# Causal attention's last group in halves, row 0 of the last stage centred by GpSimd and rounded first, weight clips at other places

**Profile.** The page is one execution under the profiler, slowest core; times in us unless marked ns, Lnnn a source line. Parts: engine busy times, 40 slices in busy tenths (PEclk is TensorE's granted clock), DMA queues, the critical chain, the costliest instruction groups (busy, mean ns, idle before and its releaser), DMA issues.

```text
span 230.7 us, 5811 instructions; the slowest of 8 cores (229.1 to 230.7 us)
## 1 busy us (share of the span) xinstructions
PE 203.7 (88%) x2329; PEld 173.2 (75%) x2329; DVE 162.6 (70%) x395; ACT 131.5 (57%) x275; POOL 114.5 (50%) x138
## 2 busy tenths in 40 slices
PE   0075799899999999999999999999989998999992
PEld 0072489886979999999998977666679987898351
DVE  0798999665654677745556797998775685579991
ACT  2198660362626666546654737778758707766542
POOL 1378101299460059978972154999710049703500
PEclk9999999999999999999999999999999999999999
DMA  6999999999821004764000195000011000000001
GB/s 154 303 341 327 330 341 311 360 318 326 259 72 72 0 3 136 198 212 139 0 3 0 31 297 163 1 3 0 3 3 6 0 0 3 3 1 7 0 0 45
DMA packets 11738, 27.52 MB, mean 119 GB/s; under 512 B 4094, under 2 KB 5246, under 8 KB 10688
## 3 DMA queue, kind: packets, MB, share of 16 engines
q1 hardware_dynamic: 11472, 26.33, 36.6%
q0 software_dynamic: 240, 0.83, 1.2%
HBM read 26.86 MB, written 0.26 MB: 118 GB/s over the span
## 4 chain that ended last, share of the span: by engine, by line
PE 59%; DVE 22%; POOL 7%; ACT 4%; issue 4%; DMA 3%; DVEq 0%; POOLq 0%; ACTq 0%
PE moe_ps_g L1464 8%; PE moe_ps_u L1464 7%; PE moe_ps_y L1487 6%; PE causal_ps_s L2187 3%; PE ca_ps_s L1879 3%; DMA wkv_xs<-in_x_all 3%; PE ca_ps_o L1892 3%; PE ret_ps_bank L197 2%; POOL experts_low L894 2%; PE ca_ps_m L1859 2%; PE ca_ps_q L1906 2%; PE causal_ps_p L2195 2%; POOL experts_low L1334 2%; PE swi_ps_y L1487 2%; DVE wkv_xs L543 1%
## 5 line engine op out<-in xcount | busy, mean ns | idle before, releaser
L1334 POOL TENSOR_TENSOR experts_low<-ahead_moe_raw,experts_high 128x768 fp32r<-128x768 f32 x18 | 35.1, 1967 | 19.7 <-ACT experts_high L1281 19.7
L197 PE MATMUL wkv_ps_free<-all_ones_bf 128*128 128x128 bf16 x280 | 18.4, 230 | 12.5 <-POOL wkv_shift L480 12.5
L197 PEld LDWEIGHTS wkv_ps_free<-all_ones_bf 128*128 128x128 bf16 x280 | 17.7, 104 | 12.9 <-issue 12.8
L1727 DVE TENSOR_REDUCE ca_neg_max<-ca_ps_m 128x2 fp32r<-128x512 f32 x32 | 20.5, 685 | 2.1 <-PE ca_ps_m L1859 2.0
L1808 ACT ACTIVATE ca_prob<-ca_ps_s 128x512 f32<-128x512 f32 x32 | 16.7, 602 | 5.2 <-PE ca_ps_s L1879 4.8
L1379 DVE TENSOR_TENSOR moe_hid_l<-moe_hid,moe_hid_h 128x512 fp32r<-128x512 f32 x12 | 14.2, 1193 | 7.5 <-ACT moe_hid_h L1315 7.4
L894 POOL TENSOR_TENSOR experts_low<-ahead_moe_raw,experts_high 128x768 fp32r<-128x768 f32 x8 | 16.3, 2065 | 1.2 <-DVE ret_yn L854 1.0
L1281 ACT CAST experts_high<-ahead_moe_raw 128x768 fp32r<-128x768 f32 x18 | 15.0, 833 | 1.9 <-PE moe_ps_y L1487 1.9
L1343 DVE TENSOR_TENSOR moe_silu<-moe_silu,moe_ps_u 128x512 f32<-128x512 f32 x12 | 8.2, 687 | 10.7 <-ACT moe_silu L1287 10.7
L1487 PE MATMUL moe_ps_y<-experts_high,moe_hid_h 128*128 128x256 f32 x52 | 14.8, 285 | 0.4 <-DVE moe_hid_l L1423 0.4
L2153 ACT ACTIVATE causal_prob<-causal_ps_s,causal_neg 128x128 f32<-128x128 f32 x32 | 11.4, 373 | 6.3 <-DVE causal_neg L2077 6.3
(11 more groups left out here) (399 smaller groups left out, 634.9 us busy)
## 6 DMA issues: line engine op xcount, KB each, us to landing
ahead_moe_raw<-in_moe_w SPq DMA_DIRECT2D x13, 768.0 KB, 6.3
swi_w_swi_raw<-in_swi_w SPq DMA_DIRECT2D x1, 2304.0 KB, 10.6
wkv_xs<-in_x_all SPq DMA_DIRECT2D x4, 512.0 KB, 7.9
all_v<-in_ctx SPq DMA_DIRECT2D x2, 1024.0 KB, 13.0
all_vt<-in_ctx_t SPq DMA_DIRECT2D x1, 2048.0 KB, 24.3
all_bit_wq<-in_ca_k SPq DMA_DIRECT2D x1, 1024.0 KB, 17.3
ahead_ret_pack<-in_ret_pack SPq DMA_DIRECT2D x1, 1024.0 KB, 20.2
all_bit_raw<-in_bit_gate_w SPq DMA_DIRECT2D x1, 1024.0 KB, 22.0
```

What stands on the lines that cost most here:

```text
L197: nc.tensor.matmul(bank[:, 0:P], g.ones_bf[:], g.ones_bf[:], start=True, stop=True)
L1334: nc.gpsimd.tensor_tensor(g.low[:, t % ring], g.moe_raw[:, t % RAW], g.high[:, t % ring], ALU.subtract).then_inc(low_ready, 1)
L1727: nc.vector.tensor_reduce(neg_max[:, u % 2, :, m, MAXROW:MAXROW + 1], ps_m[(NBLK * u + m) % 3][:], AX.X, ALU.max, negate=True).then_inc(ma ...
```

**Timings so far.**

- median of 3 runs: 234.13 us (233.74 to 234.48)
- the profiled execution: 232.55 us
- its span, slowest core (all: 229.1 to 230.7): 230.7 us
- busy, share of the span: PE, DVE, ACT, POOL: 88%, 70%, 57%, 50%
- chain that ended last: PE, DVE, POOL, ACT, issue, DMA: 59%, 22%, 7%, 4%, 4%, 3%
- granted TensorE clock, mean of a core: 0.988 to 1.000
- SwiGLU's second row enters, causal attention, last part (by the chain): from 167.6, 188.9, 212.9 us

**Task.**

```python
x = x + tanh(g_xattn[2]) * channel_attention(layernorm(x), ctx)
x = x + tanh(g_ffn[2]) * swiglu(layernorm(x))             # 256 -> 704 -> 256, ternary weights
x = x + tanh(g_xattn[3]) * causal_attention(layernorm(x), ctx, ctx)   # 16 heads of 16, chunk 128
x = x + tanh(g_ffn[3]) * bit_ffn(layernorm(x))            # 256 -> 1024 -> 256

def bit_linear(x, w, b):
    gamma_x = clip(max(abs(x), axis=-1), 1e-05)
    x_dq = clip(round(x * 127 / gamma_x), -128, 127) * gamma_x / 127
    gamma_w = clip(mean(abs(w)), 1e-05)
    w_dq = clip(round(w / gamma_w), -1, 1) * gamma_w
    return x_dq @ w_dq.T + b

bit_ffn(x) = bit_linear(silu(bit_linear(x, gate)) * bit_linear(x, val), out)
```

**Modification.** The last group's four transposes no longer wait for all four exponentials: each waits for its own, the first two go to one PSUM bank, the last two to another; VectorE copies the first half to SBUF and ScalarE the second. GpSimd computes row 0's centring for the last part, ahead of the inverse root. VectorE takes row 0's peak and rounds row 0 before it weighs row 1; row 0's scale steps come after that weighing and before row 1 is added. PE transposes the rounded row 0 before it turns row 1 back, and two pieces of filler are cut (6 to 4, 5 to none). GpSimd adds the output bias to both rows at its end. In channel attention clip 3 goes to clip 2, 4 and 5 move one place up; clip 6 moves from ahead of SwiGLU's second normalisation to behind its split, and the rounding of the last half of weights from the start of ScalarE's SwiGLU queue to its end.

```diff
@@ -1169,10 +1169,9 @@
         nc, g = self.nc, self.g
         last = NT - 1
         self.norm.sums(nc, dve, [last])
-        self.last_clips(6)
         self.normed(dve, last)
         self.lower(dve, last)
-        self.last_clips(7)
+        self.last_clips(6, 7)
         for n in range(4):
             w = weight_half(g.bit_raw, 4 + n // 2)
             if n % 2 == 0:
@@ -1189,10 +1188,11 @@
         nc.scalar.preload_act_table_set("silu_and_others")
         act.wait_ge(g.clipped, 8)
         round_half(nc, g, 3).then_inc(self.late_rounded, 1)
-        for i in (4, 5):
-            act.wait_ge(self.late_clipped, 2 * (i - 3))
-            round_half(nc, g, i).then_inc(self.late_rounded, 1)
-        act.wait_ge(self.late_rounded, 4)
+        self.round_late(act, 4)
+
+    def round_late(self, act, i):
+        act.wait_ge(self.late_clipped, 2 * (i - 3))
+        round_half(self.nc, self.g, i).then_inc(self.late_rounded, 1)
 
     def tensor(self, pe):
         nc, g = self.nc, self.g
@@ -1324,6 +1324,9 @@
             nc.scalar.copy(of_row(hid_h[:, LAST % 2], r), of_row(hid[:, LAST % 2], r)).then_inc(row_high, 1)
         if routed:
             sum_sizes(nc, act, g, 2)
+        else:
+            source.round_late(act, 5)
+            act.wait_ge(source.late_rounded, 4)
 
     @block.gpsimd
     def _(pool):
@@ -1762,16 +1765,15 @@
             maximum(k, 3)
         queries_with_max(NU - 1)
         normalise(2)
-        clips(2)
+        clips(2, 3)
         added(0)
         dve.wait_ge(stats_done, 1)
         following.norm.sums(nc, dve, [0])
-        clips(3)
+        clips(4)
         following.normed(dve, 0)
-        clips(4)
+        clips(5)
         normalise(3)
         following.lower(dve, 0)
-        clips(5)
         added(NT - 1)
         dve.wait_ge(stats_done, NT)
 
@@ -2025,6 +2027,8 @@
     pt_made = ph.sem("pt_made")
     even_pt_ready = ph.sem("even_pt_ready")
     odd_pt_ready = ph.sem("odd_pt_ready")
+    last_pt_made = ph.sem("last_pt_made")
+    last_pt_ready = ph.sem("last_pt_ready")
     o_made = ph.sem("o_made")
     rec_ready = ph.sem("rec_ready")
     placed_ready = ph.sem("placed_ready")
@@ -2089,9 +2093,14 @@
             nc.vector.tensor_tensor(placed[:, n % 2], each, where, ALU.mult).then_inc(placed_ready, 1)
 
         def transposed(n):
-            dve.wait_ge(pt_made, n + 1)
+            units = GRP
+            if n < NGC - 1:
+                dve.wait_ge(pt_made, n + 1)
+            else:
+                dve.wait_ge(last_pt_made, 1)
+                units = GRP // 2
             wait(dve, o_made, n - 1)
-            nc.vector.tensor_copy(pt[:, n % 2], ps_p[n % 2][:]).then_inc(odd_pt_ready, 1)
+            nc.vector.tensor_copy(pt[:, n % 2, 0:units], ps_p[n % 2][:, 0:units]).then_inc(odd_pt_ready, 1)
 
         def weighed(r):
             dve.wait_ge(factor_ready, r + 1)
@@ -2118,9 +2127,10 @@
                 added(0)
                 dve.wait_ge(stats_done, 1)
                 bit.norm.sums(nc, dve, [0])
-        bit.centred(dve, 0)
+        bit.peaked(dve, 0)
+        bit.rounded_input(dve, 0)
         weighed(1)
-        bit.rounded_input(dve, 0)
+        bit.scales(dve, 0)
         added(1)
         dve.wait_ge(stats_done, NT)
         bit.vector(dve)
@@ -2158,6 +2168,9 @@
                 transposed(n - 1)
             if n == HALF + 1:
                 factors_taken(0)
+        act.wait_ge(last_pt_made, 2)
+        act.wait_ge(o_made, NGC - 2)
+        nc.scalar.copy(pt[:, 1, GRP // 2:GRP], ps_s[0][:, GRP // 2:GRP]).then_inc(last_pt_ready, 1)
         factors_taken(1)
         bit.scalar(act)
 
@@ -2195,10 +2208,21 @@
                 ins = nc.tensor.transpose(ps_p[n % 2][:, i], prob[:, n % 2, i], g.ident[:])
             ins.then_inc(pt_made, 1)
 
+        def last_transposes():
+            n = NGC - 1
+            pe.wait_ge(odd_pt_ready, n // 2)
+            for i in range(GRP):
+                pe.wait_ge(prob_ready, n * GRP + i + 1)
+                ins = nc.tensor.transpose((ps_p[1] if i < GRP // 2 else ps_s[0])[:, i], prob[:, 1, i], g.ident[:])
+                if i % 2:
+                    ins.then_inc(last_pt_made, 1)
+
         def values(n):
 
             pe.wait_ge((even_pt_ready, odd_pt_ready)[n % 2], n // 2 + 1)
             for i in range(GRP):
+                if n == NGC - 1 and i == GRP // 2:
+                    pe.wait_ge(last_pt_ready, 1)
                 b, h = divmod(n * GRP + i, CH)
                 for tile in range(P // QW):
                     part = slice(tile * QW, (tile + 1) * QW)
@@ -2228,15 +2252,17 @@
                 queries(1)
             if n == HALF + 3:
                 result(0)
-            if within(n - 1, NGC):
+            if within(n - 1, NGC - 1):
                 transposes(n - 1)
-            if n == NGC:
-                factors(NGC - 1)
             if within(n - 2, NGC):
                 if n - 2 < NGC - 1:
                     factors(n - 2)
+                if n == NGC:
+                    last_transposes()
+                    factors(NGC - 1)
                 values(n - 2)
-        keep_busy(nc, g, ps_s[1][:, 0], 6)
+        keep_busy(nc, g, ps_s[1][:, 0], 4)
+        bit.queries(pe, 0)
         result(NT - 1)
         bit.tensor(pe)
 
@@ -2290,6 +2316,7 @@
         self.q_ready = ph.sem("q_ready")
         self.qt_made = ph.sem("qt_made")
         self.qt_ready = ph.sem("qt_ready")
+        self.centre_ready = ph.sem("centre_ready")
         self.scale_ready = ph.sem("scale_ready")
         self.splitting = ph.sem("splitting")
         self.parts_ready = ph.sem("parts_ready")
@@ -2328,6 +2355,14 @@
 
         nc, step = self.nc, self.step
         step(nc.vector.tensor_scalar(self.cen[:, r], self.g.x[:, r], self.norm.mean(r), None, ALU.subtract))
+        self.peak_of(r)
+
+    def peaked(self, dve, r):
+        dve.wait_ge(self.centre_ready, r + 1)
+        self.peak_of(r)
+
+    def peak_of(self, r):
+        nc, step = self.nc, self.step
         step.on(nc.vector.tensor_reduce(self.peak[:, r:r + 1], self.cen[:, r], AX.X, ALU.max, apply_absolute_value=True))
 
     def rounded_input(self, dve, r):
@@ -2403,7 +2438,6 @@
                                            self.base[:, r], ALU.mult, ALU.add).then_inc(g.x_ready, 1)
 
         self.norm.sums(nc, dve, [1])
-        self.scales(dve, 0)
         self.centred(dve, 1)
         self.rounded_input(dve, 1)
         self.scales(dve, 1)
@@ -2489,13 +2523,22 @@
         pool.wait_ge(g.bias_loaded, 16)
         nc.gpsimd.tensor_scalar(self.gated_bias[:], g.out_bias[:], g.gates[:, 7:8], None, ALU.mult).then_inc(
             self.bias_gated, 1)
+        pool.wait_ge(self.norm.var_ready, self.norm.base + 1)
+        nc.gpsimd.tensor_scalar(self.cen[:, 0], g.x[:, 0], self.norm.mean(0), None, ALU.subtract).then_inc(
+            self.centre_ready, 1)
         self.norm.on_gpsimd(nc, pool, g, [0])
-        pool.wait_ge(self.bias_gated, 1)
-        with_bias(0)
         inverse_parts(0)
         self.norm.on_gpsimd(nc, pool, g, [1])
         inverse_parts(1)
-        with_bias(1)
+        pool.wait_ge(self.bias_gated, 1)
+        for r in range(NT):
+            with_bias(r)
+
+    def queries(self, pe, r):
+        pe.wait_ge(self.q_ready, r + 1)
+        for h in range(CH):
+            ins = self.nc.tensor.transpose(self.ps_q[r][:, h], self.rnd[:, r, h * P:(h + 1) * P], self.g.ident[:])
+        ins.then_inc(self.qt_made, 1)
 
     def tensor(self, pe):
         nc, g = self.nc, self.g
@@ -2503,12 +2546,6 @@
         out_w = g.bit_wq[2].rearrange("p (h n) -> p h n", n=C)
         ps_g, ps_v, half = self.ps_g, self.ps_v, self.half
 
-        def queries(r):
-            pe.wait_ge(self.q_ready, r + 1)
-            for h in range(CH):
-                ins = nc.tensor.transpose(self.ps_q[r][:, h], self.rnd[:, r, h * P:(h + 1) * P], g.ident[:])
-            ins.then_inc(self.qt_made, 1)
-
         def inverses(r):
             pe.wait_ge(self.parts_ready, r + 1)
             nc.tensor.transpose(self.ps_i[:, r], self.inv_parts[:, r].rearrange("p a b -> p (a b)"),
@@ -2530,8 +2567,6 @@
             wait(pe, self.hid_ready, 2 * (r - 1) + i + 1)
             product(ps_v[i], val_w, r, i)
 
-        queries(0)
-        keep_busy(nc, g, ps_g[0], 5)
         gate(0, 0)
         value(0, 0)
         inverses(0)
@@ -2542,7 +2577,7 @@
         bias(ps_v[0], 1, 0, 0).then_inc(self.val_made, 1)
         bias(ps_g[1], 0, 0, 1).then_inc(self.gate_made, 1)
         value(0, 1)
-        queries(1)
+        self.queries(pe, 1)
         bias(ps_v[1], 1, 0, 1).then_inc(self.val_made, 1)
         inverses(1)
         gate(1, 0)
```

**Outcome.** The kernel now needs 1.5% more time.

| | before | after |
|---|---|---|
| median of 5 runs | 233.74 us | 236.69 us |
| ratio, 95% interval | | 1.0151 (1.0119 to 1.0183) |
| profiled execution, slowest span | 232.55, 230.7 us | 236.47, 234.6 us |
| granted clock, mean of a core | 0.988 to 1.000 | 0.971 to 1.000 |
| busy on the slowest core: PE, DVE, ACT, POOL | 88%, 70%, 57%, 50% | 89%, 70%, 56%, 50% |

A forecast was written before the change was run, and what follows sets the result against it. DVE was taken to set the order around the change, with PE waiting for it or following it. From 234.1 us, 0.9 us in the front and 0.1 us in the tail came off, giving 233.1 us, range 232.3 to 234.0.

The forecast's parts named there:

- With that clip moved ahead of the wait for tile 0: Channel attention on DVE: the second tile's addition starts near 167.16 instead of 167.54, saving 0.38 us.
- The sixth clip moves behind the split: DVE around SwiGLU's second normalisation: the last clips end 0.3 us later, with no gain claimed.
- PE need not wait at all: SwiGLU's start: without ScalarE's rounding, silu starts near 175.5 and PE's 0.36 us stand goes; another 0.5 us gained.
- Front: 0.9 us: Channel attention and SwiGLU's start: the moved clip's 0.38 us and the moved rounding's 0.5 us, together 0.9 us gained.
- near 0.8 us: End of causal attention: GpSimd's centring of row 0 from about 209.26, judged by its pass of the same size (0.73).
- 0.5 us later: End of causal attention: row 1 is weighed only after row 0 is rounded at 211.7, 0.5 us later than 211.18.
- 0.45 us back: Three scale steps ahead of the centring at 214.64 move into the wait for the result, winning 0.45 us.
- the tail: End of causal attention and last part: 0.3 us lost, 0.45 us back, part held by GpSimd's root; net 0.1 gained.
- Row 0's gate comes 0.6 us earlier: Last part: DVE reaches that gate's product only after row 1's scales; from there the chain of waits is DVE.
- strongest way to slower: Slow root and centring: row 1 weighed near 212.3, tail loses 0.9 us, front keeps 0.3: 234.7 us; chance of slower 0.07.

**Why the prediction was wrong: it left the granted clock out.**

The main cause: the new order lets TensorE finish row 0's products in the last part early and stand until VectorE has rounded row 1; the filler that would have pushed those products back against row 1 was cut; and the granted clock then falls to its lower level, 1.2 of 2.4 GHz, on most cores. The prediction took row 0's earlier start on TensorE to be free and gave the cut filler no price; that step failed. From VectorE's first product to the last addition the cores took 10.1 us before, and 12.4 to 13.9 us on six of eight cores after. With 5 pairs of filler matmuls put into that one stand the changed kernel took 233.38 us (ratio to before 0.9974, 0.9941 to 1.0007) instead of 236.69 (1.0151). With all of the cut filler back it took 233.63 (1.0029): row 0's products then begin later and last until row 1 is rounded, and 8 of 72 core executions still had a mean clock below 0.98, against 21 of 40. The same 5 pairs in the stand ahead of row 0 left it slower (236.70 us, ratio 1.0083, 1.0037 to 1.0129), and the kernel before with the filler cut but the old order took 233.78 (0.9983): it takes the order and the open stand together. The loss is not in the moved weight passes: with only these the kernel took 232.69 us (0.9964), and with only the rest of the change 236.63 (1.0139). The Trainium skill says in "TensorE: Matmul & The Clock Gate", section "What's actually happening", that a gate sets TensorE's clock to one of two levels by how busy the engine has been recently. The traces agree: the granted clock is at 1.00 or near 0.50, and in the 4 us around VectorE's first product of the last part PE was busy 3.24 us ahead of the fall, and 3.66 with the filler in, where no core fell. Why two cores of eight kept their clock stays open: core 3 has the same 3.24 and stays at 1.00. The Trainium skill says in the same section, of the rise to the upper level, that its point differs from run to run; no run here shows whether that holds for the fall.

Point by point:

"With that clip moved ahead of the wait for tile 0 the addition starts near 167.16, so 0.38 us go" (the clip is a pass over weights on VectorE, the addition that of channel attention's second tile). Right where nothing collides: from VectorE's last `ca_qs_max` to that addition it was 7.82 us, and 7.46 on three cores of after. On the others it was 8.1 to 8.7 us, which the prediction didn't see: there clip 3 or, on core 6, clip 2 ahead of it (2.33 us) runs beside one of GpSimd's passes over SwiGLU's weights, and with clip 3 now behind clip 2 the first tile is held up. Timeline of core 7 of after:

```profile
159.85 2.15 POOL L1677 TENSOR_TENSOR swi_w_swi_low<-swi_w_swi_raw,swi_w_swi_high 128x768 fp32r<-128x768 f32 x1
...
160.35 2.20 DVE L1711 TENSOR_SCALAR all_bit_raw<-all_bit_raw 128x1024 f32<-128x1024 f32 x1
...
162.47 0.47 DVE L180 SCALAR_TENSOR_TENSOR all_x<-ca_ps_m,all_gates,all_x 128x256 f32<-128x256 f32 x1
```

On core 1 of after, where no GpSimd pass over weights runs beside it, the same clip takes 0.70 us; here it ends 0.55 us after GpSimd's pass (159.85 + 2.15 = 162.00, 160.35 + 2.20 = 162.55). The Trainium skill, "SBUF — State Buffer", section "SBUF: two separate sides", states that VectorE, in some of its operations, and GpSimd hold a shared pair of ports exclusively for a whole instruction. The row agrees: the clip ends only after GpSimd's pass has, by nearly its own undisturbed time. On core 7 the clock was then at half for some 3 us of filler. That a longer stand of PE caused this isn't shown, as cores 0 and 5, whose clips took 2.19 and 2.20 us, had PE busy only 0.34 and 0.33 us of one microsecond there (166 to 167) and stayed at 1.00. Core 7 of after:

```profile
166.00:167.00 1.00, 0.77 (x11) 0.97 0.00 0
167.00:168.00 1.00, 1.00 (x12) 0.50 0.08 2
...
169.00:170.00 1.00, 1.00 (x12) 0.50 0.15 4
```

"The sixth clip moves behind the split", which the prediction priced at no gain. Wrong, and to the good: the clip had held up the very root for which VectorE waited, GpSimd's inverse root of the variance for SwiGLU's second tile. The root took 0.98 us beside the clip on core 1 of before, and 0.55 without it. Core 1 of before:

```profile
169.00 0.75 DVE L1164 TENSOR_SCALAR all_bit_raw<-all_bit_raw,all_gw_inv 128x1024 f32<-128x1024 f32 x1
169.16 0.98 POOL L155 TENSOR_TENSOR swi_in_rstd<-swi_in_var,all_minus_half 128x1 f32<-128x1 f32 x1 [3.03 <-DVE swi_in_var L138]
```

Core 1 of after, with the tile's last product and addition and the last rounding ahead of silu:

```profile
166.49 0.44 PE L1915 MATMUL ca_ps_m<-all_ident,ca_at 128*128 128x128 f32 x2
...
166.96 0.48 DVE L180 SCALAR_TENSOR_TENSOR all_x<-ca_ps_m,all_gates,all_x 128x256 f32<-128x256 f32 x1 [0.16 <-PE ca_ps_m L1915]
...
168.59 0.55 POOL L155 TENSOR_TENSOR swi_in_rstd<-swi_in_var,all_minus_half 128x1 f32<-128x1 f32 x1 [2.38 <-DVE swi_in_var L138]
...
173.76 1.15 ACT L214 ACTIVATE all_bit_wq<-all_bit_raw,all_minus_magic 128x1024 bf16<-128x1024 f32 x1 [0.24 <-DVE all_bit_raw L1181]
```

From the second tile's addition to SwiGLU's first product it was 4.10 us and is 3.67 on seven cores of after (5.16 on core 7, at half clock). With only the clips and the rounding moved it is 3.67 too, and with only the rest of the change 4.10.

"PE need not wait at all", since ScalarE's last rounding of weights no longer stands ahead of its silu: "another 0.5 us." Right: from SwiGLU's first product to the first causal score 17.1 us became 16.5 on all cores; the last rounding ahead of silu now ends at 174.91, and PE's wait for VectorE is gone.

"Front: 0.9 us", the sum for the moved clips and rounding. Right in sum, but by luck: a gain and a collision were both missed. On undisturbed cores the two stretches up to the first causal score gave 1.4 us (11.9 to 11.1 and 17.1 to 16.5), and the kernel before with only these moves measured 0.9964, which is 0.8 us.

GpSimd centres row 0 in "near 0.8 us", and row 1 is weighed "0.5 us later". Near: the centring took 1.03 us and the weighing came 0.6 us later. The three scale steps give "0.45 us back". Right: from the weighing to VectorE's first product of the last part 5.72 us became 5.26. From the first causal score to the end (the tail) the cores with full clock lost 0.1 us instead of gaining 0.1.

"Row 0's gate comes 0.6 us earlier, but DVE reaches its product only after row 1's scales, and from there to the end the chain of waits is DVE." This step failed. That the earlier gate (row 0's first product in the last part) wins nothing was right. That it costs nothing was not: work moved forward left a hole of 0.42 us behind it, the clock fell, and at half clock the chain of after goes through PE from 217.8 to 228.9 us. The prediction counted the filler ahead of the result only as a delay, and the 5 pairs ahead of row 0's products not at all.

Its strongest way to slower, a root of row 0 so late that row 1 is weighed near 212.3, and a weak front, was not what happened: 234.7 us by it (a sum that leaves out the 0.45 us of the scale steps), while the root was there at 210.84, row 1 was weighed at 211.79, and the front gained.

**What to carry to other kernels.**

Filler matmuls belong to the stretch that they cover, so when work on TensorE is moved earlier, look where the hole comes out behind it and put filler there, before any filler is cut. Read the granted clock core by core: here the fastest core improved by 0.9 us and the slowest got worse by 3.9, with the same instructions on PE and VectorE in the lengthened stretch, and it was a clock that fell on some cores; the time is that of the slowest core, so it pays in full. A long pass on VectorE beside a long one on GpSimd can be priced only from rows where both run together.

**What the runs showed of the hardware that was not expected.**

- The place of a short stand mattered, not the sum in the tail: in the old order with the filler cut PE was busy 3.27 of the 4 us that end 3 us ahead of VectorE's first product and 3.76 of the next 4 (core 3), and the clock stayed on all cores; in the new order with filler ahead of row 0 it was busy 4.00 and 3.24 (core 0), and the clock fell on 6 of 8.
- The program alone doesn't decide it: in the changed kernel PE was busy 3.45 to 3.46 us and 3.24 in these windows on cores 2 and 3, which stayed at 1.00, and on cores 1, 4 and 7, which fell. On core 7 the clock was at half from about 218 to 228.5 us, although PE was busy nearly throughout.
- A VectorE pass over 128 x 1024 that takes 0.70 us alone took 2.20 beside GpSimd's pass over 128 x 768, and GpSimd's root of one column took 0.98 us beside such a pass and 0.55 without it.
